# Embedding: the second image pair's channel load moved ahead of image 1's paired rows on the load queue

### What does this kernel compute?

```python
def _L0_tok_ref(x, conv1_w, conv1_b, bn_gamma, bn_beta, bn_mean, bn_var, conv2_w, conv2_b):
    b, c, h, w = x.shape                                   # 4, 64, 64, 64
    y = jnp.einsum('oc,bchw->bohw', conv1_w, x) + conv1_b[None, :, None, None]
    ...                                                    # batch norm
    y = jax.nn.relu(y)
    wdyn = jnp.einsum('ok,bkhw->bohw', conv2_w, y) + conv2_b[None, :, None, None]
    patches = _unfold(x)                                   # 3x3 shifts of x, padded by 1
    out = jnp.einsum('bckhw,bkhw->bchw', patches, wdyn)
    return out.reshape(b, h * w, c)
...
h = jnp.concatenate([tok(x), txt(x_txt)], axis=1)
h = h + attn(layernorm(h));  h = h + moe0(layernorm(h))
h = h + retention(layernorm(h));  h = h + moe1(layernorm(h))
```

### What does the change do?

The two transfers of `xch_load(1)` (channels of images 2 and 3) are issued ahead of the four of `rows_pairs(1)` (image 1's rows for rowsA), where they were issued behind them. Nothing else differs.

```diff
@@ -1521,8 +1521,8 @@
             rows_pairs(0)
             wdyn_load(1)
             rows_single(1)
+            xch_load(1)
             rows_pairs(1)
-            xch_load(1)
             for dst, src in ((gam, "L0_attn_gamma"), (bet, "L0_attn_beta"), (lgb[:, 0:E], "L1_ffn_bg"), (lgb2, "L1_ffn_bias")):
                 sp.dma_start(dst[:, :], A[src].partition_broadcast(P)).then_inc(S("row_in"), 16)
```

### Where does the old version spend its time?

How to read it: one execution, slowest core, us unless ns; L and a number is a source line. 1 busy time by engine, 2 the same in 40 slices (tenths; PEclk the granted TensorE clock), 3 DMA queues, 4 the chain that set the end, 5 groups by cost and what they waited for, 6 DMA issues and landing times. The chain is left out here.

```text
span 1112.3 us, 18194 instructions
## 1 busy us (share of the span) xinstructions
PE 969.1 (87%) x7254; PEld 571.7 (51%) x7254; DVE 724.5 (65%) x1368; ACT 440.6 (40%) x645; POOL 252.4 (23%) x172
## 2 busy tenths in 40 slices
PE   3859966899999979999998799999589999999996
PEld 0313355577767645454443577777444444444442
DVE  2958787744445466767677488888656666666652
ACT  1010145233333344454543222323155656666653
POOL 1000054063443440000001144444322111211100
PEclk8889989899999989999999899999889999999999
DMA  6959030000000000000000000000156555585653
GB/s 142 220 106 213 2 90 1 3 2 1 1 1 1 1 29 1 1 1 1 1 1 1 15 29 16 29 29 15 27 127 140 124 125 119 127 182 115 134 126 89
DMA packets 39938, 66.32 MB, mean 60 GB/s; under 512 B 28304, under 2 KB 30448, under 8 KB 37936
## 3 DMA queue, kind: packets, MB, share of 16 engines
q1 hardware_dynamic: 39414, 64.59, 25.9%
q10 hardware_dynamic: 378, 0.52, 0.2%
q0 software_dynamic: 64, 0.07, 0.0%
HBM read 59.77 MB, written 5.36 MB: 59 GB/s over the span
## 5 line engine op out<-in xcount | busy, mean ns | idle before, releaser
L427 POOL TENSOR_TENSOR ln_rs<-ln_ve,nhalf 128x12 f32<-128x12 f32 x44 | 100.6, 2286 | 320.9 <-DVE ln_ve L384 218.9
L1367 ACT ACTIVATE hc<-ps 128x768 f32<-128x768 f32 x176 | 133.0, 807 | 78.6 <-PE ps L615 78.3
L615 PE MATMUL ps<-zc,gw1x 64*64 64x384 f32 x1408 | 132.9, 493 | 9.4 <-DVE zc L1088 9.4
L626 PE MATMUL ps<-hc,gw 64*64 64x384 f32 x1408 | 129.2, 482 | 0.0
L1088 DVE SCALAR_TENSOR_TENSOR zc<-ztm,cS 128x768 f32<-128x768 f32 x88 | 99.3, 1144 | 44.2 <-DMA cS<-router_weights 41.0
L1037 DVE TENSOR_TENSOR hc<-hact,ps 128x768 f32<-128x768 f32 x88 | 83.8, 953 | 57.0 <-PE ps L551 36.6
L890 DVE TENSOR_TENSOR zs<-sig,ps 128x768 f32<-128x768 f32 x44 | 41.9, 954 | 84.7 <-PE ps L325 67.9
L1333 ACT ACTIVATE hact<-ps,fb 128x768 f32<-128x768 f32 x88 | 74.5, 897 | 56.8 <-PE ps L541 56.8
L626 PEld LDWEIGHTS ps<-hc,gw 64*64 64x64 f32 x1408 | 53.9, 133 | 59.6 <-issue 54.9
L615 PEld LDWEIGHTS ps<-zc,gw1x 64*64 64x64 f32 x1408 | 50.0, 133 | 61.1 <-issue 58.5
L452 POOL TENSOR_TENSOR lnbuf<-hid,ln_mean 128x768 f32<-128x768 f32 x21 | 31.6, 1504 | 201.1 <-DVE ln_mean L440 200.9
(11 more groups left out here) (240 smaller groups left out, 1724.8 us busy)
## 6 DMA issues: line engine op xcount, KB each, us to landing
cS<-router_weights SPq DMA_DIRECT2D x88, 384.0 KB, 8.7
rowsA<-in_x_rows_dram SPq DMA_DIRECT2D x16, 528.0 KB, 14.8
rowsB<-in_x_rows_dram SPq DMA_DIRECT2D x8, 528.0 KB, 12.8
tabc<-in_tables_dram SPq DMA_DIRECT2D x11, 384.0 KB, 2.9
out_dram<-hid SPq DMA_DIRECT2D x8, 384.0 KB, 10.9
xch<-in_x_dram SPq DMA_DIRECT2D x4, 512.0 KB, 8.7
lnbuf<-in_x_dram SPq DMA_DIRECT2D x2, 1024.0 KB, 28.2
out_dram<-hid SPq DMA_DIRECT2D x4, 256.0 KB, 3.7
```

Source lines behind the costliest of these rows:

```text
L427: p.tensor_tensor(ln_rs[:, par], ln_ve[:, par], nhalf[:, :], ALU.pow).then_inc(S(ph + "rs_ready"), 1)
L615: mm = pe.matmul(ps[half[f], 2 * (u % 2) + h, 0:TW], gw1x[half[h], P * e + 64 * f:P * e + 64 * f + 64], zc[half[h], k, :], start=True, sto ...
L626: mm = pe.matmul(ps[half[h], ZX + r, 0:TW], gw2[half[r], e, :], hc[half[r], u % 4, h, :], start=(e == 0), stop=(e == 7), skip_group_check= ...
L1367: s.activation(hc[:, u % 4], ps[:, b:b + 2, 0:TW], ACT.Relu).then_inc(S("xh_act"), 1)
```

### How fast was the old version?

| what | before |
|---|---|
| median of 3 runs | 1115.61 us (1109.55, 1115.61, 1115.82) |
| profiled execution | 1114.08 us |
| its span in the profile | 1112.3 us |
| PE busy | 969.1 us (87%) |
| DVE busy | 724.5 us (65%) |
| mean granted TensorE clock | 0.964 |

### Did it help?

New time over old: 0.9897, so faster.

| what | before | after |
|---|---|---|
| median | 1114.94 us (1109.55 to 1115.82, 4 runs) | 1103.20 us (1100.06 to 1103.67, 4 runs) |
| profiled execution, its span | 1114.08 us, 1112.3 us | 1103.67 us, 1101.9 us |
| PE busy, DVE busy | 969.1 us, 724.5 us | 969.9 us, 724.1 us |
| mean granted TensorE clock | 0.964 | 0.973 |

The ratio is 0.9897, 95% interval 0.9865 to 0.9929: 1.0% faster, 11.5 us of 1114.9 (7.9 to 15.1). The spans of the two profiled executions differ by 10.4 us. No engine got less work; what went is a wait.

A forecast was written before the change was run, and what follows sets the result against it. The prediction took one FIFO of loads to bound the kernel where the change acts, with TensorE waiting for the second pair's channels. Taking the 9.7 us gain from 1115.6 us gave 1105.9 us, range 1099.5 to 1111.

The forecast's parts named there:

- The mechanism: Embedding: TensorE idles 10.72 us for the second pair's channels, queued behind rowsA; loading them earlier leaves about 1 us.
- The size of the move by bytes over rate: Load queue before the pair 1 convolution: 2.16 MB at 222 GB/s take 9.7 us; channels land near 56.6 us.
- The price on VectorE: Image 1's terms: rowsA's last half lands at about 66.3 us; VectorE stalls up to 8 us, TensorE unaffected.
- The rival: Image 2's loads: weights' store lands up to 8 us late behind rowsA transfers; time 1115 us, no separate chance given.
- The bound of 1%: Whole kernel: 1105.9 us, just short of 1% faster; chances 0.27 faster by over 1%, 0.70 within, 0.03 slower.

The follow-up runs named there:

- the load too early: Channel load issued ahead of rowsA of image 0 too, against the kernel before, where it stood behind image 1's rowsA; 1114.76 us in its one execution.
- one place further: Channel load issued ahead of rowsB of image 1 as well, against the changed kernel's order, passing 3.2 MB instead of 2.16; 1101.77 us, ratio 0.9883 to before.

### Why was the prediction right in direction and size, and what it left out?

The forecast was 1105.9 us, range 1099.5 to 1111, from a gain of 9.7 us; measured was 1103.2 us, 1.0% faster, 11.5 us by the ratio (7.9 to 15.1) and 10.4 us by the spans of the two profiled executions. The mechanism was right. That the size came out so close is in part luck: one term was 0.7 us too large, another of 1.3 us was missing. The forecast also started from 1115.61 us, the median of three times before, where a fourth brought it to 1114.94.

The main cause is the one it named: TensorE had run out of work and waited for the second image pair's channels, which stood behind 2.16 MB of rows on a first-in, first-out queue. The wait fell from 10.72 us to 1.33. That the end of this wait, with the clock that hangs on it, is enough for the whole gain is shown: with the order of the loads as before and the wait alone removed (the second pair's convolution read the first pair's channels, which were already there, so that images 2 and 3 got weights that are not theirs) the kernel took 1101.97 us against 1114.39, 12.7 us less by the ratio (10.9 to 14.6), and the embedding ended at 126.13 us, where it ends at 126.28 with the change and ended at 136.56 before. In that run image 0's terms happened to end 0.8 us early, and a fall of the clock behind the convolution cost 1.7 us. With the channel load moved past half of those bytes the second pair's convolution started 4.73 us earlier, with all of them 8.98.

**The size of the move by bytes over rate (9.7 us): nearly right.** The forecast took the 2.16 MB that the channel load passes at 222 GB/s. The convolution began 8.98 us earlier (57.34 against 66.32). The loads ahead were issued 0.3 us later in this execution than in the one before (image 1's rowsB at 32.06 against 31.78), which is less than half of the missing 0.7 us; what the rest is stays open.

**The missing term: the clock.** The sum took the time from the convolution's start to image 1's first term as unchanged. It was 7.32 us before and 6.03 after. During the long wait the granted clock had fallen to 0.50 (1.2 GHz), and the first 3 us of the convolution ran at it; with the wait at 1.33 us it stayed at 1.00 (2.4 GHz). With the load order of before and TensorE kept busy in the wait by 10 matmuls whose results are not used, this stretch was 6.03 us too, and the kernel took 1112.23 us against 1114.39, 2.4 us less by the ratio (0.7 to 4.2). So 8.98 + 1.29 = 10.27 us is where the terms start earlier (63.37 against 73.64), and the embedding's end moves by 10.28. The Trainium skill, "TensorE: Matmul & The Clock Gate", section "What's actually happening", says that the default state is the slow one, 1.2 GHz, and that activity releases it to 2.4. The trace agrees: 0.50 at the end of the wait of 10.72 us, 1.00 where the wait was 1.33. The same term works the other way when the load passes only half of the bytes: in the wait of 6.20 us that was left the clock fell too, and the stretch took 8.07 us.

**The price on VectorE: right.** It was to stall up to 8 us for image 1's rows and have terms four and five by about 71, before TensorE needs them. It waited 3.85 and 1.78 us, had them by 69.1, and TensorE took them at 73.86. What pays for the change is the stock of finished terms in VectorE's ring of six buffers. The kernel before had all six made by 65.1 us, 8.5 us before TensorE took the first; now three are made when the wait begins (58.91 us), and they last TensorE until 73.86. Where there was no such stock, the same move only moved the wait: with the channel load ahead of image 0's rowsA, TensorE stood 8.43 us in image 0 and the terms began at 71.47 instead of 63.37.

**The rival (the weights' store collides with the moved rows and delays image 2's loads by up to 8 us, which gives the gain back): real, but smaller than the slack.** ScalarE issued the last four stores at 63.35 to 64.72, and the loads that wait for it were issued at 69.70, 4.98 us later; before, with no load under way, it was 74.99 to 76.27, 1.28 us. So image 2's loads came only 6.57 us earlier, not 10.3. VectorE felt it (2.27 and 0.96 us of waits), TensorE did not: image 2's first term was done near 82.5 and taken at 84.32. Some 1.8 us of slack was left there. The delay was 3.7 us. That the rows still under way make it is borne out by the other runs: where the loads had all landed before the stores (half of the bytes passed; 10 or 20 matmuls in the wait; the load too early) it was 1.27 to 1.29 us from the last store to the loads, and where they had not (one place further; no wait for the channels, with the loads in the order of before) 5.06 and 5.32. The Trainium skill, "DMA: Bandwidth & Descriptors", section "Queues, rings and completion order", says that ScalarE's and SyncE's queues use the same 16 engines, which go round between them packet by packet; the 3.7 us longer way of the stores agrees with such sharing, though no run here shows the packets' turns.

**The bound of 1%.** The forecast put 0.70 on a change within 1%, with a sum just short of it; the ratio lies at 1.03%, just beyond, and its interval (0.7% to 1.4%) holds both. The terms that the trace shows, 8.98 and 1.29 us, make 0.92%; the 1.2 us between them and the ratio stand in no row, so on which side of 1% the change lies is not shown.

### What carries over to other kernels?

On a queue that is worked off in order, a load lands later by the bytes ahead of it over the rate: find the engine that has run out of work, and put its load ahead of loads whose consumer has finished results in stock. Move it no further than the stock reaches: passing loads that are just in time only moves the wait. Count with a TensorE wait also what the slower clock costs the work behind it, and follow the stores and loads that now fall into the time when other loads are still under way.

### What did the runs show that was not expected?

- Idle time is not the only thing that lowers the granted clock. In two kernels that came to the second pair's convolution without a long wait (the one that read the first pair's channels; the one with 20 matmuls in the wait) it fell to 0.50 for some 3 us, just behind the lightly loaded convolution, and the first three terms took 12.26 us instead of 10.57. In four others with the same stretch (the change; the channel load one place further; too early; 10 matmuls in the wait) it did not. What decides it stays open.
- The rest of the kernel, which no edit here touches, took 972.9 to 978.6 us in the profiled executions (span less the embedding's last matmul). With half of the bytes passed it was 972.9, with the load too early 978.6. Differences of 2 us between these kernels are therefore read from where TensorE starts the terms, not from single times.
- A float matmul of 128x512 is two records in this trace: 20 matmuls made 40 records and 17.43 us, 0.87 us each.
